# Key/value tables from four 32-row products side by side, in two bursts per quad

**Profiler page.** One profiled execution on the slowest core, in us unless ns is written; L12 is line 12 of the kernel. 1 busy time (PEld: TensorE's weight loads), 2 busy tenths in 40 slices (PEclk: granted clock), 3 DMA queues, 4 the chain that ended last, 5 costly groups with the idle time before them and its releaser, 6 DMA issues.

```text
span 6810.3 us, 154383 instructions
## 1 busy us (share of the span) xinstructions
PE 4694.4 (69%) x62060; PEld 2603.1 (38%) x62061; DVE 4301.5 (63%) x5672; ACT 2602.5 (38%) x4591; POOL 4391.9 (64%) x4258
## 2 busy tenths in 40 slices
PE   2344368887888788878887888788888888882100
PEld 2232234444444444444444444444444444442000
DVE  3545467777777777777777777777777773442221
ACT  1111134444444444444444444444444443441001
POOL 2777777777777777777777777777777760000530
PEclk8555579997999799978997998789989987886555
DMA  3122122212221222122212221212221110004127
GB/s 106 28 56 59 33 58 61 63 37 62 60 60 40 64 59 60 41 65 54 60 45 65 54 60 45 65 48 60 51 52 36 36 33 24 6 7 165 53 64 225
DMA packets 339324, 394.85 MB, mean 58 GB/s; under 512 B 78296, under 2 KB 213848, under 8 KB 337240
## 3 DMA queue, kind: packets, MB, share of 16 engines
q1 hardware_dynamic: 202968, 241.20, 11.8%
q0 software_dynamic: 135680, 143.93, 9.3%
HBM read 231.15 MB, written 152.11 MB: 56 GB/s over the span
## 4 chain that ended last, share of the span: by engine, by line
PE 39%; POOL 17%; DVE 16%; issue 10%; DVEq 6%; DMA 5%; ACT 5%; PEldq 1%; SPq 1%; ACTq 0%; PEld 0%; POOLq 0%
POOL big L561 15%; PE ps L1395 11%; PE ps L1406 7%; PE ps L1415 5%; PE ps L1429 4%; PE ps L1302 3%; PE ps L1333 2%; POOL big L582 2%; DVEq L993 2%; ACT big L711 2%; PE ps L1381 2%; DVE big L1020 2%; ACT big L692 2%; DVE big L992 2%; DVE big L986 1%
## 5 line engine op out<-in xcount | busy, mean ns | idle before, releaser
L561 POOL DMA_INDIRECT big<-kv_table,big x4096 | 4242.1, 1036 | 1354.2 <-issue 1244.0
L1395 PE MATMUL ps<-big,cst 32*64 32x256 f32 x18432 | 968.6, 430 | 294.7 <-ACT big L692 137.0
L1020 DVE TENSOR_TENSOR big<-big,ps 128x512 f32<-128x512 f32 x1152 | 722.9, 683 | 663.8 <-PE ps L1395 660.1
L692 ACT ACTIVATE big<-ps 128x512 f32<-128x512 f32 x1152 | 605.1, 597 | 1083.6 <-PE ps L1395 1079.9
L1395 PEld LDWEIGHTS ps<-big,cst 32*64 32x64 f32 x18432 | 515.3, 146 | 868.0 <-issue 812.6
L1406 PE MATMUL ps<-big,wgt 128*128 128x512 f32 x1152 | 719.2, 715 | 1.6 <-issue 1.6
L644 ACT ACTIVATE big<-big 128x1024 f32<-128x1024 f32 x256 | 270.6, 1057 | 909.0 <-DVE big L986 908.9
L1415 PE MATMUL ps<-big,wgt 128*128 128x512 f32 x1152 | 539.9, 616 | 31.8 <-DVE gm L862 22.3
L956 DVE TENSOR_TENSOR big<-big 128x1024 f32<-128x1024 f32 x256 | 314.0, 1227 | 349.8 <-DMA big<-kv_table,big 329.9
L1429 PE MATMUL ps<-big 64*32 64x144 f32 x16384 | 400.0, 332 | 119.5 <-DVE big L1029 70.1
L1343 PE MATMUL ps<-cst,big 128*128 128x128 f32 x2048 | 327.0, 312 | 217.4 <-ACT big L644 217.2
(11 more groups left out here) (151 smaller groups left out, 6503.8 us busy)
## 6 DMA issues: line engine op xcount, KB each, us to landing
kv_table<-big SPq DMA_DIRECT2D x64, 1024.0 KB, 6.7
big<-kv_table,big POOLq DMA_INDIRECT x4096
big<-x SPq DMA_DIRECT2D x128, 256.0 KB
xn_dram<-big SPq DMA_DIRECT2D x8, 2112.0 KB
y_dram<-big SPq DMA_DIRECT2D x65, 256.0 KB, 2.0
x_dram<-big SPq DMA_DIRECT2D x64, 256.0 KB
big<-y_dram SPq DMA_DIRECT2D x32, 512.0 KB, 4.2
big<-x_dram SPq DMA_DIRECT2D x32, 512.0 KB, 5.5
```

The source lines that it names most:

```text
L561: pool.indirect_dma_start(gat[:, n % GB, s, :], None, kv_entries[m % 2], bass.IndirectOffsetOnAxis(ap=idx[:, j * NS + s:j * NS + s + 1], a ...
L692: act.activation(wide[:, r], ps[:, bank["wide", e * KG + r], :], ACT.Copy).then_inc(wide_ev, 1)
L1020: dve.tensor_tensor(samp.rearrange("p (b m k) s -> p m b k s", b=NB, m=KG)[:, r, b:b + 2, k], wide[:, r].rearrange("p (b s) -> p b s", b=2 ...
L1395: ins = pe.matmul(ps[a * 64:(a + 1) * 64, bank[name, e * KG + r], b * NQ * PP:(b + 1) * NQ * PP] .rearrange("p (q s) -> p q s", s=PP), c(n ...
```

**Old kernel.**

| what | value |
|---|---|
| time, median of 3 (lowest to highest) | 6803.15 us (6801.35 to 6818.03) |
| profiled execution, time and span | 6812.08 us, 6810.3 us |
| busy: TensorE, VectorE, ScalarE, GpSimd | 4694.4, 4301.5, 2602.5, 4391.9 us |
| GpSimd gathers (line 561) | 4096, from 108.2 to 5597.4 us |
| table matmuls (line 1302) | 1024 instructions, 307.6 us busy |
| table evictions (line 947) | 256, median 692 ns |
| chain that ended last | PE 39%, POOL 17%, DVE 16%, issue 10% |

**Task.**

```python
qkv = jnp.einsum('bchw,oc->bohw', x, qkv_w) + qkv_b[None, :, None, None]
k_sel = _grid_sample_zeros(k, grid)
v_sel = _grid_sample_zeros(v, grid)
...
dots = jnp.einsum('wnqd,wnkd->wnqk', q, kw) * SCALE
attn = jax.nn.softmax(dots, axis=-1)
out = jnp.einsum('wnqk,wnkd->wnqd', attn, vw)
...
x = x + _L0_conv_ref(_gn(x), ...)
x = x + _L1_conv_ref(_gn(x), ...)
```

**Patch.** Each product now takes one strip's 32 partitions as its contraction (a 32x128 stationary tile and 64 moving columns of the weight), and the four strips write four PSUM banks. Four columns make one burst of 32 products. The bursts stand in the third and the ninth step of a middle quad (k of 2 and 8); VectorE evicts a burst with four additions of 128x512, one per strip, and the table's layout in SBUF for the store is as before. In the first image's table, a burst waits for all evictions of the burst before it.

```diff
--- before.py
+++ after.py
@@ -62,6 +62,7 @@
 CH = 512
 
 SB0, MISC, ACC, RING = 0, 2, 3, 4
+TABS = 2, 8
 
 CONST = {"ident": P, "jc": 1, "ic": 1, "hm": 2 * 2, "den": 2 * C, "same": P, "rel0": PP, "isoff": 1, "ismsk": 1,
          "mine": 2, "chx": HR, "chy": HR, "chm": HR, "jb": 1, "wide": KG * PS * PS, "tall": KG * PS * PS,
@@ -97,8 +98,8 @@
             order += [("wide", k * KG + m) for m in range(KG)] + [("tall", k * KG + m) for m in range(KG)]
         if unit and k in (6, 7):
             order += [("val", 2 * t + a) for t in range(3 * (k - 6), 3 * (k - 5)) for a in range(2)]
-        if tabs and k < 8:
-            order.append(("tab", k))
+        if tabs and k in TABS:
+            order += [("tab", TABS.index(k) * NB + s) for s in range(NB)]
         if rows and k == 10:
             order += [("row", m) for m in range(6)]
         if rows and k == 11:
@@ -938,16 +939,16 @@
                 last.then_inc(idx_ready, 1)
                 dve.drain()
 
-            def column(m, g, x, bank):
-
-                if x == 0 and NU * (m - 1) + g > 0:
+            def columns(m, g, s, bank):
+
+                if s == 0 and NU * (m - 1) + g > 0:
                     dve.wait_ge(tab_stored, g * 16 + (m - 1) * (16 * NU))
-                dve.wait_ge(tab_mm, g * TC + (m * XC + x + 1))
-                t = (tab if m else tab0[g]).rearrange("p (n x r f) -> p n x r f", n=NS, x=TC, r=2)
-                dve.tensor_tensor(t[:, :, x].rearrange("p n r f -> p r n f"),
-                                  ps[:, bank, :].rearrange("p (r n f) -> p r n f", r=2, n=NS),
-                                  w("kvb").rearrange("p (n f) -> p n f", n=NS).unsqueeze(1).broadcast_to([P, 2, NS, KV]),
-                                  ALU.add).then_inc(tab_ready, 1)
+                dve.wait_ge(tab_mm, g * TC + (m * XC + s + 1))
+                t = (tab if m else tab0[g]).rearrange("p (h s x k) -> p s h x k", h=HEADS, s=NB, k=2 * KV)[:, s]
+                dve.tensor_tensor(t.rearrange("p h x (r f) -> p h (x r) f", r=2),
+                                  ps[:, bank, :].rearrange("p (h x f) -> p h x f", h=HEADS, f=KV),
+                                  w("kvb").rearrange("p (h s f) -> p s h f", h=HEADS, s=NB)[:, s].unsqueeze(2)
+                                  .broadcast_to([P, HEADS, 2 * TC, KV]), ALU.add).then_inc(tab_ready, 1)
 
             def corner_sums(n, u, j, first=False):
 
@@ -1108,8 +1109,9 @@
                     if unit and k in (6, 7):
                         for i in range(3 * (k - 6), 3 * (k - 5)):
                             evict_values(i)
-                    if tabs and k < 8:
-                        column(m + 1, (q - 2) * 2 + k // 4, k % 4, bank["tab", k])
+                    if tabs and k in TABS:
+                        for s in range(NB):
+                            columns(m + 1, (q - 2) * 2 + TABS.index(k), s, bank["tab", TABS.index(k) * NB + s])
                     if rows and k == (9 if edge else 8):
                         places_of()
                     if unit and k == 10:
@@ -1137,8 +1139,8 @@
             positions(0, 0)
             corner_weights(0, 0)
             for g in range(XC // TC):
-                for x in range(TC):
-                    column(0, g, x, RING + x)
+                for s in range(NB):
+                    columns(0, g, s, RING + s)
             corner_sums(0, 0, (0, 16 * NS), first=True)
             key_blocks(0)
             scores(0)
@@ -1294,14 +1296,20 @@
                     last = pe.matmul(ps[0:NWS, ACC, w2 * 64:(w2 + 1) * 64], act_in[:, w2::2], w("wos"), start=True, stop=True)
                 last.then_inc(os_mm, 1)
 
-            def column(m, g, x, bank):
-
-                if x == 0:
-                    pe.wait_ge(xst_ready, g + (m * NU + 1))
-                for r in range(2):
-                    last = pe.matmul(ps[:, bank, r * 256:(r + 1) * 256], (xst if m or g % 2 == 0 else xst1)[:, r, x], w("wkv"),
-                                     start=True, stop=True)
-                last.then_inc(tab_mm, 1)
+            def columns(m, g, banks):
+
+                pe.wait_ge(xst_ready, g + (m * NU + 1))
+                pe.sem_inc(pe_turn, 1)
+                for x in range(TC):
+                    for r in range(2):
+                        for s in range(NB):
+                            of = slice(s * C, (s + 1) * C)
+                            ins = pe.matmul(ps[:, banks[s], :].rearrange("p (h x r f) -> p x r h f", h=HEADS, x=TC, r=2)[:, x, r],
+                                            (xst if m or g % 2 == 0 else xst1)[of, r, x],
+                                            w("wkv")[of].rearrange("p (h s f) -> p s h f", h=HEADS, s=NB)[:, s],
+                                            start=True, stop=True)
+                            if x == TC - 1 and r == 1:
+                                ins.then_inc(tab_mm, 1)
 
             def queries(m, j, n):
 
@@ -1431,6 +1439,13 @@
                                                 .rearrange("p (k s) -> p k s", s=PP), patch[m_, i, b * C:(b + 1) * C],
                                                 samp[m_, b * K2:(b + 1) * K2, i * PP:(i + 1) * PP], start=True, stop=True)
                     ins.then_inc(val_mm, 1)
+
+                def table(half):
+
+                    tasks = [("tab", half * NB + s) for s in range(NB)]
+                    for task in tasks:
+                        free(task)
+                    columns(m + 1, (q - 2) * 2 + half, [bank[task] for task in tasks])
 
                 def row(r):
 
@@ -1490,6 +1505,8 @@
                         spread(k, 1)
                         if not edge and k in taps and k < 5:
                             offset_tap(taps[k] + 1)
+                    if tabs and k == TABS[0]:
+                        table(0)
                     if unit and k == 6:
                         pe.wait_ge(samp_ready, (n + 1) * (NE * KG))
                         pe.wait_ge(pat_ev, (n + 1) * 4)
@@ -1511,6 +1528,8 @@
                             pe.wait_ge(off_ev, n + 2)
                             pe.sem_inc(pe_turn, 1)
                         combine(gn_index(0, m + 1))
+                    if tabs and k == TABS[1]:
+                        table(1)
                     if unit and k == 8:
                         pe.wait_ge(val_dve, (n + 1) * NP)
                         pe.wait_ge(val_act, (n + 1) * NP)
@@ -1522,9 +1541,6 @@
                     if unit and k in (8, 9):
                         for i in range(5 * (k - 8), min(5 * (k - 7), K2)):
                             conv_tap(i)
-                    if tabs and k < 8:
-                        free(("tab", k))
-                        column(m + 1, (q - 2) * 2 + k // 4, k % 4, bank["tab", k])
                     if rows and k == 10:
                         pe.wait_ge(pos_ready, n + 2)
                         pe.sem_inc(pe_turn, 1)
@@ -1549,10 +1565,10 @@
             pe.wait_ge(gm_ready, 1)
             offsets_of(0)
             for g in range(XC // TC):
-                for x in range(TC):
-                    if g:
-                        pe.wait_ge(tab_ready, (g - 1) * TC + x + 1)
-                    column(0, g, x, RING + x)
+                if g:
+                    pe.wait_ge(tab_ready, g * TC)
+                    pe.sem_inc(pe_turn, 1)
+                columns(0, g, [RING + s for s in range(NB)])
             queries(0, 0, 0)
             keys(0)
             dots(0, first=True)
```

**After the run.** Change in run time: +1.2%.

The changed kernel takes 6886.74 us (median of 4 runs, 6875.42 to 6897.63) against 6802.97 us before (4 runs): a ratio of 1.0118, 95% interval 1.0092 to 1.0144, so it is slower. The profiled execution took 6876.45 us, 64 us more than that of before.

A forecast was written before the change was run, and what follows sets the result against it. The prediction took GpSimd's gathers to bound the kernel. It summed 6803 us, plus 8 us for step 3, plus 13 us for the first table, less some 12 us of possible gain, to 6812 us, range 6735 to 6890 us.

The forecast's parts named there:

- three near chances: Whole kernel: 0.34 for faster, 0.28 for within 0.3%, 0.38 for slower.
- The gathers pace the kernel, and a faster TensorE can win little: Middle quads: GpSimd's back-to-back gathers set the pace; full gain from a faster TensorE 1.3% of 4,700 us, some 60 us.
- A burst waits for all four ring banks; give back 3.8 us and lose 0.3 us more per quad: Step 3: burst waits for tall evictions, next wide products for four table evictions; 3.8 us saving gone, about 8 us lost.
- A burst takes about 2.6 us: Middle quads: 64 matmul instructions at an estimated 40 ns, against 4.5 us before; 3.8 us less TensorE time per quad.
- The rival case: Middle quads: bursts at half the estimate, quads 2 us shorter, gathers down to 1.307 us, about 6750 us; faster had 0.34.
- The first table ends 13 us later: First image's table: each burst waits for four evictions, about 5.5 us times 8, 44 us against 30.62 us; stores may hide some.

**Why the range held and the size did not.**

**The main cause.** In step 3 of each middle quad the four 32-row strips finish their banks together, and VectorE's order puts the four evictions (2.48 us) ahead of the attention's outputs. TensorE's next queries need those outputs: TensorE idles up to 2.80 us, where it idled 1.14 us before, and then runs for a while at half clock, 1.2 GHz: over ten microseconds its clock is 0.73 of full on average, down to 0.50 in the worst quads, where it was 1.00 before. A middle quad takes 88.2 us in place of 85.4 us (means of 24), and GpSimd, which had gathered without a pause, waits 97.1 us in all for free buffers (4.0 us before). With VectorE's outputs put ahead of the evictions and nothing else changed, the kernel took 6805.15 us, 0.9995 of before, against 1.0118 for the change: the whole loss hangs on that order.

**The forecast** was 6812 us, 6735 to 6890 us, with slower the likeliest of three near chances; 6886.74 us lies 3 us inside the end of the range. The sum put the loss at 9 us; it is 84 us. That the range held is luck: the mechanism that made the loss was not in the sum.

**"The gathers pace the kernel, and a faster TensorE can win little": right while nothing holds the consumers up.** TensorE's table matmuls fell from 307.6 to 150.0 us, and yet the variant with VectorE's outputs first is only level with before (6805.15 against 6809.67 us); GpSimd's wait for buffers there is 3.7 us. In the change itself the consumers became the slower side.

**"A burst waits for all four ring banks; give back 3.8 us and lose 0.3 us more per quad": the step that failed.** The banks cost what was said, in kind: 1.07 us of waiting ahead of the burst. With VectorE's outputs first, the wide products waited 0.68 us for their banks, and nothing was lost. But the wide products were named as what waits behind it, where it was the queries, through VectorE's order. And the clock was left out: the untouched wide, tall and offset products took 1756.8 us in place of 1687.8 us, 69 us more. Three unused products of 128x512 put into the idle time (2.85 us per quad) left the outputs as late as they were and brought the ratio from 1.0118 to 1.0042; the same products put into step 7 brought it to 1.0082. Bursts of 128-row products, whose banks finish one after another, made the outputs nearly as late (9.2 us against 9.5 us), left TensorE 1.14 us idle, kept the clock, and cost 0.15%. So late outputs were cheap in a kernel whose TensorE stood idle no longer than before and kept its clock.

**"A burst takes about 2.6 us": mis-sized, without effect.** It took 2.01 us in step 3 at full clock. The rival case, that cheaper bursts would shorten the quads by 2 us and give 6750 us, had its condition met and did not come.

**"The first table ends 13 us later": right in kind, short in size.** A burst there took 3.69 us, not 2.6 us, and waited 2.77 us for the evictions: 6.46 us per burst, and the first gather left at 126.59 us in place of 108.21 us, 18.4 us later. The clock was left out here too: an instruction of these bursts lasts 416 ns, as at half clock in the loop (270 ns at full), while the gapless table of before reached full clock some 6 us after its start. At 2.01 us a burst, eight of them would have taken 38 us against 30.6 us before (an estimate). The sum carried the delay to the end. With the first table put back and the loop as changed, the ratio went from 1.0118 to 1.0084 (intervals overlap), and at 2100 us 1507 gathers had left against the changed kernel's 1493: 14 gathers, or 19 us. Against the same loop, then, the late start stays. Against before, something else makes it good: the kernel before had issued 1486 gathers by then, and with VectorE's order mended the kernel began its gathers as late, at 127.0 us, had issued 1486 too, and lost nothing.

**Evictions against the burst.** The Trainium skill, "TensorEngine Tiling (Array Packing)", says under PSUM Bottleneck that once tiling speeds TensorE up, emptying PSUM may become the limit. The trace agrees: 2.01 us of burst against 2.48 us of evictions, with none of them under the burst.

**What stays open.** How the loss splits between the clock and the late outputs is known only roughly. From the queries of step 4 to those of step 7 the changed kernel takes 21.0 us on average; with the added work in the idle time, at full clock and with outputs as late, it takes 18.7 us. That is 2.3 us for the clock, out of the 4.0 us by which a quad of the changed kernel (88.2 us) is longer than with the outputs first (84.2 us); it is an estimate from one profile each. By the times, filling the idle time regains 0.76 of 1.18 points, though it adds work of its own. The same work in step 7 seems to regain 0.36 (with intervals that overlap), but not behind the idle time, where the clock stays at 0.75: it ends another half-clock stretch, in steps 7 to 9. Nor is it shown why GpSimd gathers quicker in the changed kernels than before until about 2100 us, which makes the late start good.

**What to carry to other kernels.**

Packing products so that several banks finish together turns spread-out evictions into one block. Ask what stands behind that block in the evicting engine's order, and put whatever TensorE waits for ahead of it. Price idle time on TensorE in the middle of a dense stretch with the work behind it at half clock, not with its own length, and read that from groups that the change does not touch. Work removed from an engine that does not set the pace won nothing here, but the new waits made its side the slow one.

**What the runs showed of the hardware.**

- In 24 middle quads TensorE stood idle 1.9 to 2.8 us behind a burst and its transposes, and in all 24 its clock fell: over the ten microseconds behind, it was 0.50 in four and 0.69 to 0.83 in the others. Idle times of 0.92 and 1.14 us round a burst of 3.69 us left it at 1.00, in all 24.
- The same burst of 64 matmul instructions of 32x128 by 64 columns took 2.01 us at a recorded clock of 1.00 and 3.69 us at 0.50. In the first table it took 3.69 us each time, with 2.77 us idle between bursts: half clock, though the profile prints 1.00, as its record of the clock has no entry before 239 us. A clock printed before the first entry of that record is not a measured one; the duration of an instruction that also runs later tells more.
- From 300 to 900 us GpSimd issued 462 gathers (154, 155 and 153 per 200 us) with VectorE's order mended, 458 in the changed kernel (152, 153 and 153), and 453 (150, 150 and 153) before. It may be how its work falls against VectorE's; no run isolates that.
